# A graph kernel's edge loop: the order in which SyncE issues the index and attribute loads of a visit

## The chip, the cores and the metric

The kernel runs on one core of one Trainium2 chip. The metric is the device time of one execution in microseconds (us); lower is better.

## The reference

The inputs are 6,250 nodes with 256 features each, 200,000 edges (`src`, `dst`, sorted by `dst`), 64 attributes and a weight for every edge. A first graph layer with four heads is added to x and normalised. The second layer is where the change lies; with its layer norm and its six weight matrices it computes:

```
x_norm = layernorm(x, ln_g, ln_b)
q = x_norm @ Wq.T + bq;  k = x_norm @ Wk.T + bk;  v = x_norm @ Wv.T + bv
dk = silu(edge_attr @ Wdk.T + bdk)          # 200000 x 256
dv = silu(edge_attr @ Wdv.T + bdv)
attn = sum(q[dst] * k[src] * dk, axis=1)
attn = silu(attn) * cosine_cutoff(edge_weight)
msg  = v[src] * dv * attn[:, None]
agg  = segment_sum(msg, dst)                # 6250 x 256
out  = layernorm(x + (x + agg @ Wo.T + bo))
```

## The kernel before

Ahead of the edge stage the kernel writes q into a table `q_tab` and k and v side by side into a table `kv_tab`, both in DRAM. `edge_stage` then takes the edges in 98 blocks of 2,048. A block is 16 tiles of 128 edges, in 4 groups (0 to 3) of 4 tiles (`GROUP`); groups 0 and 1 are the first half, 2 and 3 the second. A block is visited once for every window of 128 destination nodes that it touches; here the trace has 98 visits. The last stage, `output_stage`, multiplies the sums by Wo and normalises.

Each engine has a loop of its own over the visits, written by hand; semaphores with counts held in registers tie them together. In one visit:

- SyncE loads the attributes of each group (`load_attr(c, t)`, two DMAs of 128 KB, once VectorE has done with that group's attributes of the visit before: `low_ready[c]`), the indices of each half (`load_idx(half, t)`, 4 KB, once `idx_free[half]` says that its buffer is free), the q rows of the window (`q_next`, 256 KB), and it stores the sums of the visit before (`store_sums`, 128 KB) and loads the prior sums of a window (`load_prior`, 128 KB). `load_prior` first waits for the store just issued to have landed (`stored`), because it may read the same rows.
- GpSimd gathers k and v by index: 16 indirect DMAs of 128 rows x 2 KB, numbered k0 to k15 (`gather_half(0)` issues k0 to k7, `gather_half(1)` k8 to k15). After the third gather of a half it waits until every gather of the other half has landed (`FREED = 3`), and then raises `idx_free` of that other half. So the first half's index buffer is released between k10 and k11, and the second half's between k2 and k3 of the following visit.
- ScalarE rounds the attributes (`round_attr`), applies silu to the gates, scales the one-hot matrices (`weigh`), and in step 1 of a visit takes over the q rows (`take_window`: it waits for `q_landed` and copies `q_next` to `q_win`).
- TensorE computes gates, spreads q rows over edges (`gather_q`), and sums messages (`segment_sum`).
- VectorE multiplies the gathered rows by the gates (`gate_rows`), makes the dot products, takes the low part of the attributes (`low_attr`), and in step 3 adds the window's sums to the prior ones (`take_sums`, which waits for `prior_landed` and `stored`).

A step c of ScalarE, TensorE and VectorE handles several groups at once: attributes of group c, gates of group c-1, gathered rows of group c-2, weights of group c-3 (`slot`).

Of the kernel before, what the change touches and what calls it, by code (L numbers as in the profile page):

```python
# [805 lines left out]
def edge_stage(nc, shared):  # L806
# [10 lines left out]
    with nc.cleanup_on_exit(), ExitStack() as ctx:  # L817
# [37 lines left out]
        def visits(eng, t):  # L855
            return eng.value_load(walk[0:1, 0, bass.ds(t, 1)], min_val=1, max_val=-(-N // P))
# [4 lines left out]
        def window_row(eng, first, r):  # L861
            return nc.s_assert_within(first + r * P, 0, NP - P,
                                      skip_runtime_bounds_check_because="a window starts at or below the largest dst")
# [12 lines left out]
        with nc.Block() as block:  # L876
            @block.sync
            def _(sp):
                visit = Visits(sp, "sp_e", "prev prev2 now16 next16")
                row_before, row_before2 = sp.alloc_register("sp_row_before"), sp.alloc_register("sp_row_before2")  # L880
                sp.reg_mov(row_before, 0)
                sp.reg_mov(row_before2, 0)

                def load_attr(c, t):
                    sp.wait_ge(go, 1)
                    sp.wait_ge(low_ready[c], visit.prev)
                    part = attr_groups[bass.ds(t * (GROUPS * R) + c * R, R), :]
                    sp.dma_start(attr[0:R, c, :], part).then_inc(attr_landed[c], 16)
                    sp.dma_start(attr[R:P, c, :], part).then_inc(attr_landed[c], 16)

                def load_idx(half, t):
                    sp.wait_ge(go, 1)
                    sp.wait_ge(idx_free[half], visit.prev)
                    sp.dma_start(idx[:, half * HALF:(half + 1) * HALF],
                                 src_tiles[:, bass.ds(t * BLOCK_TILES + half * HALF, HALF)]).then_inc(idx_landed[half], 16)

                def rows_of(register):
                    row = nc.s_assert_within(sp.snap(register), 0, NP - P,
                                             skip_runtime_bounds_check_because="it is a window's first row")
                    return sum_tab[bass.ds(row, P), :]  # L900

                def store_sums(taken, register):
                    sp.wait_ge(go, 1)
                    sp.wait_ge(sums_ready, taken)
                    sp.dma_start(rows_of(register), sums[:]).then_inc(stored, 16)

                def load_prior(register):

                    sp.wait_ge(go, 1)
                    sp.wait_ge(stored, visit.now16)  # L910
                    sp.dma_start(prior[:], rows_of(register)).then_inc(prior_landed, 16)

                with sp.Fori(0, BLOCKS) as t:
                    n = visits(sp, t)
                    node = sp.value_load(walk[0:1, 1, bass.ds(t, 1)], min_val=0, max_val=N - 1)
                    with sp.Fori(0, n) as r:
                        load_attr(0, t)
                        load_attr(1, t)
                        load_idx(0, t)
                        load_attr(2, t)  # L920
                        load_attr(3, t)
                        sp.wait_ge(go, 1)
                        sp.wait_ge(q_ready, visit.prev)
                        sp.dma_start(q_next[:], q_tab[bass.ds(window_row(sp, node, r), P), :]).then_inc(q_landed, 16)
                        store_sums(visit.prev2, row_before2)
                        load_idx(1, t)
                        load_prior(row_before)
                        sp.reg_mov(row_before2, row_before)
                        sp.reg_mov(row_before, window_row(sp, node, r))
                        visit.step()  # L930
                store_sums(visit.prev2, row_before2)
                load_prior(row_before)
                store_sums(visit.prev, row_before)
                sp.wait_ge(stored, visit.next16)
                sp.sem_inc(all_stored, 1)
# [521 lines left out]
```

## Time and profile before

| | us |
|---|---|
| median of 3 runs | 2580.59 |
| lowest, highest | 2577.64, 2597.78 |
| the profiled execution, its own time | 2602.45 |
| its span, first to last instruction | 2600.4 |

Busy shares of the span: TensorE 87%, VectorE 83%, ScalarE 74%, GpSimd 65%. The page's 40 slices of the span show an even level from the sixth slice to the thirty-eighth: that is the edge stage, whose gathers start at 298.0 us and end at 2498.6 us. Everything else takes about 400 us. Times in timelines are microseconds from the start of the span.

### The profile page before, as it was taken

What the parts mean: (1) busy time and instruction counts of PE and PEld (TensorE: products, weight loads), DVE (VectorE), ACT (ScalarE), POOL (GpSimd) and SP (SyncE); (2) the same over time, 40 slices, a digit from 0 to 9 for tenths busy, and PEclk for the clock granted to TensorE, in tenths of its full rate; (3) what the DMA queues carried; (4) which work ended last, traced back from release to release, by engine and by line L of the source; (5) the groups of instructions that cost most, each with busy time, mean ns of one, the idle gap of its engine ahead of it and who ended that gap; (6) DMA issues with size and microseconds to landing.
All of it is one profiled execution on the core that took longest, in us unless ns stands there. A gap on an engine that the chain in (4) does not pass through costs nothing. (4 is left out here: it accounts for less than half of the span.)

```text
span 2600.4 us, 50519 instructions
## 1 busy us (share of the span) xinstructions
PE 2271.2 (87%) x12110; PEld 1836.1 (71%) x12110; DVE 2151.1 (83%) x6172; ACT 1933.2 (74%) x4100; POOL 1683.7 (65%) x1791
## 2 busy tenths in 40 slices
PE   6588899998999899989999899989888999989976
PEld 5354577777777777777777777777777777777765
DVE  5378688888888888888888888888888888888867
ACT  4466677777877787778777788777777787778846
POOL 1476466666666666666666676666666676667761
PEclk9799899999999999999999999999999999999998
DMA  9575688888888888888888888888888888888862
GB/s 296 122 194 170 212 251 256 259 261 255 257 257 260 255 257 252 258 251 255 261 257 261 255 262 262 256 253 258 256 253 252 259 260 254 254 255 262 260 218 99
DMA packets 319094, 636.12 MB, mean 245 GB/s; under 512 B 83484, under 2 KB 140944, under 8 KB 319064
## 3 DMA queue, kind: packets, MB, share of 16 engines
q0 software_dynamic: 129840, 418.60, 52.8%
q1 hardware_dynamic: 188232, 214.41, 27.7%
q10 hardware_dynamic: 992, 2.79, 0.3%
q8 instruction: 10, 0.16, 0.0%
q14 instruction: 20, 0.16, 0.0%
HBM read 576.86 MB, written 58.74 MB: 244 GB/s over the span
## 5 line engine op out<-in xcount | busy, mean ns | idle before, releaser
L946 POOL DMA_INDIRECT e_kv<-kv_tab,e_idx x1568 | 1505.6, 960 | 696.8 <-issue 453.0
L1146 DVE TENSOR_TENSOR e_gated<-e_kv,e_gate_ps 128x1024 f32<-128x1024 f32 x788 | 957.7, 1215 | 292.0 <-DMA e_kv<-kv_tab,e_idx 289.8
L1074 ACT ACTIVATE e_gate_ps<-e_gate_ps 128x1024 f32<-128x1024 f32 x786 | 793.9, 1010 | 395.8 <-PE e_gate_ps L1007 388.8
L1006 PE MATMUL e_gate_ps<-wd_hi_lo,high 128*128 128x512 f32 x1572 | 711.6, 453 | 206.7 <-DVE e_gated L1146 204.7
L994 PE MATMUL e_sum_ps<-e_gated,weighed_hot 128*128 128x256 f32 x3168 | 815.7, 380 | 15.1 <-issue 12.9
L994 PEld LDWEIGHTS e_sum_ps<-e_gated,weighed_hot 128*128 128x128 f32 x3168 | 572.4, 190 | 94.5 <-issue 13.7
L1007 PE MATMUL e_gate_ps<-wd_bias,low 128*128 128x512 f32 x1572 | 620.2, 395 | 0.0
L1156 DVE CUSTOM_DVE_ANT_0 e_gated<-e_gated,e_q_ps 128x256 f32<-128x256 f32 x1576 | 590.3, 409 | 1.8 <-PE e_q_ps L1026 1.7
L1090 ACT ACTIVATE weighed_hot<-hot,e_attn 128x128 f32<-128x128 bf16 x1580 | 517.1, 401 | 80.9 <-DVE e_attn L1166 80.6
L1006 PEld LDWEIGHTS e_gate_ps<-wd_hi_lo,high 128*128 128x128 f32 x1572 | 295.3, 188 | 333.3 <-issue 205.3
L1025 PE MATMUL e_q_ps<-q_win,hot_t 128*128 128x256 f32 x1572 | 404.4, 288 | 1.7
L1026 PE MATMUL e_q_ps<-q_win,hot_t 128*128 128x256 f32 x1572 | 395.9, 282 | 0.0
L1007 PEld LDWEIGHTS e_gate_ps<-wd_bias,low 128*128 128x128 f32 x1572 | 297.0, 189 | 40.1
L1025 PEld LDWEIGHTS e_q_ps<-q_win,hot_t 128*128 128x128 f32 x1572 | 296.9, 189 | 39.1 <-DVE e_dot L1156 21.1
L1026 PEld LDWEIGHTS e_q_ps<-q_win,hot_t 128*128 128x128 f32 x1572 | 297.9, 189 | 17.4
L1178 DVE TENSOR_TENSOR low<-e_attr,high 64x512 fp32r<-64x512 f32 x392 | 265.4, 677 | 0.0
L1069 ACT CAST high<-e_attr 128x512 fp32r<-128x512 f32 x392 | 239.7, 611 | 0.0
L1097 ACT CAST hot_t<-e_hot_ps 128x512 fp32r<-128x512 bf16 x392 | 223.0, 569 | 0.0
L1014 PEld LDWEIGHTS e_hot_ps<-ident_bf,hot 128*128 128x128 bf16 x1568 | 133.0, 114 | 50.3
L1173 DVE TENSOR_TENSOR hot<-iota,e_place 128x512 bf16<-128x512 bf16 x392 | 162.9, 416 | 0.2 <-ACT weighed_hot L1090 0.2
L1014 PE MATMUL e_hot_ps<-ident_bf,hot 128*128 128x128 bf16 x1568 | 151.5, 219 | 0.0
L1156 DVE DVE_READ_ACCUMULATOR2_ANT e_dot<- 128x1 f32 x1576 | 121.0, 77 | 0.0
(157 smaller groups left out, 1475.5 us busy)
## 6 DMA issues: line engine op xcount, KB each, us to landing
e_attr<-attr_groups_dram SPq DMA_DIRECT2D x784, 128.0 KB, 4.7
e_kv<-kv_tab,e_idx POOLq DMA_INDIRECT x1568, 5.3
e_q_next<-q_tab SPq DMA_DIRECT2D x98, 256.0 KB, 5.1
sum_tab<-e_sums SPq DMA_DIRECT2D x100, 128.0 KB, 5.3
e_prior<-sum_tab SPq DMA_DIRECT2D x99, 128.0 KB
kv_tab<-l_kv_out SPq DMA_DIRECT2D x49, 256.0 KB, 3.8
q_tab<-l_q_out SPq DMA_DIRECT2D x49, 256.0 KB, 3.4
sum_tab<-zeros SPq DMA_DIRECT2D x10, 640.0 KB, 5.9
```

The source lines that it names most:

```text
L946: pool.indirect_dma_start(kv[:, k, :], None, kv_tab, bass.IndirectOffsetOnAxis(ap=idx[:, k:k + 1], axis=0)).then_inc(kv_landed[k // G][k % ...
L994: last = nc.tensor.matmul(sum_ps[:, 0:H], weighed_hot[:, c % 2, k, :], gated[:, c * G + k, H:2 * H], start=(c == 0 and k == 0), stop=(c == ...
L1006: nc.tensor.matmul(gate_ps[:, k, :], high[:, s % 2, cols], wd_hi_lo[:], start=True, stop=False)
L1007: last = nc.tensor.matmul(gate_ps[:, k, :], low[:, s % 2, cols], wd_bias[:], start=False, stop=True)
L1014: last = nc.tensor.transpose(hot_ps[:, k, :], hot[:, c, :, k], ident_bf[:])
L1025: nc.tensor.matmul(q_ps[:, k, :], hot_t[:, s % 2, k, :], q_win[:, 0:H], start=True, stop=False)
L1026: last = nc.tensor.matmul(q_ps[:, k, :], hot_t[:, s % 2, k, :], q_win[:, H:2 * H], start=False, stop=True)
L1074: nc.scalar.activation(gate_ps[:, 2 * p:2 * p + 2, :], gate_ps[:, 2 * p:2 * p + 2, :], ACT.Silu).then_inc(silu_ready[s][p], 1)
L1090: last = nc.scalar.activation(weighed_hot[:, s % 2, k, :], hot[:, s, :, k], ACT.Copy, scale=attn[:, s * G + k:s * G + k + 1])
L1146: nc.vector.tensor_tensor(gated[:, pair(s, p), :], kv[:, pair(s, p), :], gate_ps[:, 2 * p:2 * p + 2, :], ALU.mult).then_inc(gated_ready[s] ...
L1156: last = nc.vector.tensor_tensor_reduce(rows, rows, q_ps[:, k, :], 1.0, 0.0, ALU.mult, ALU.add, dot[:, s * G + k:s * G + k + 1])
L1178: nc.vector.tensor_tensor(low[0:R, c % 2, :], attr[0:R, c, :], high[0:R, c % 2, :], ALU.subtract).then_inc(low_ready[c], 1)
```

## The change

In SyncE's visit the first half's index load goes from third to first place. The second half's index load goes from behind the store of the sums to between the attribute loads of group 1 and group 2. No instruction is added or removed, and no wait changes.

```
                     with sp.Fori(0, n) as r:
+                        load_idx(0, t)
                         load_attr(0, t)
                         load_attr(1, t)
-                        load_idx(0, t)
+                        load_idx(1, t)
                         load_attr(2, t)
                         load_attr(3, t)
                         sp.wait_ge(go, 1)
                         sp.wait_ge(q_ready, visit.prev)
                         sp.dma_start(q_next[:], q_tab[bass.ds(window_row(sp, node, r), P), :]).then_inc(q_landed, 16)
                         store_sums(visit.prev2, row_before2)
-                        load_idx(1, t)
                         load_prior(row_before)
```

The instruction lists of TensorE, VectorE, ScalarE and GpSimd are the same in both kernels. On SyncE (an ISA row is the wait or register work ahead of a DMA) the head of a visit differs so, with `-` for before and `+` for the change:

```order
 L916 UNCONDITIONAL_BRANCH
-L888 ISA
-L888 DMA e_attr<-attr_groups_dram 64x512
-L889 DMA e_attr<-attr_groups_dram 64x512
-L888 ISA
-L888 DMA e_attr<-attr_groups_dram 64x512
-L889 DMA e_attr<-attr_groups_dram 64x512
 L894 ISA
 L894 DMA e_idx<-src_tiles_dram 128x8
```

The four attribute DMAs of groups 0 and 1 no longer stand ahead of the first half's index load. On SyncE in the middle of the visit, around the second half's index load:

```order
-L924 ISA
-L924 DMA e_q_next<-q_tab 128x512
-L898 ISA
-L905 DMA sum_tab<-e_sums 128x256
 L894 ISA
 L894 DMA e_idx<-src_tiles_dram 128x8
+L888 ISA
+L888 DMA e_attr<-attr_groups_dram 64x512
+L889 DMA e_attr<-attr_groups_dram 64x512
```

The q load and the store stood ahead of that index load; attribute loads follow it now. On SyncE at the end of the visit, ahead of the load of the prior sums:

```order
+L925 ISA
+L925 DMA e_q_next<-q_tab 128x512
+L898 ISA
+L905 DMA sum_tab<-e_sums 128x256
 L898 ISA
 L911 DMA e_prior<-sum_tab 128x256
```

The q load and the store have moved behind the second half's index load and two groups' attributes, and the load of the prior sums now follows the store directly.

## Rows read from the trace of the kernel before

**Rows 1.** The page, part 1: busy time and share of each engine.

```profile
PE 2271.2 (87%) x12110; PEld 1836.1 (71%) x12110; DVE 2151.1 (83%) x6172; ACT 1933.2 (74%) x4100; POOL 1683.7 (65%) x1791
```

**Rows 2.** Waits, all engines: who waited for whom, us in total, times, longest.

```profile
DVE e_gated L1146 <- DMA e_kv<-kv_tab,e_idx: 289.8, 287, 2.8
POOL e_kv L946 <- DMA e_kv<-kv_tab,e_idx: 241.7, 177, 2.3
```

**Rows 3.** Timeline of GpSimd, k3 and k11: start, duration, [idle before, releaser].

```profile
302.07 0.95 POOL L946 DMA_INDIRECT e_kv<-kv_tab,e_idx  x1 [0.30 <-issue]
...
313.33 0.95 POOL L946 DMA_INDIRECT e_kv<-kv_tab,e_idx  x1 [1.48 <-DMA e_kv<-kv_tab,e_idx]
...
1010.95 0.94 POOL L946 DMA_INDIRECT e_kv<-kv_tab,e_idx  x1 [1.38 <-DMA e_kv<-kv_tab,e_idx]
...
1022.02 0.95 POOL L946 DMA_INDIRECT e_kv<-kv_tab,e_idx  x1 [1.34 <-DMA e_kv<-kv_tab,e_idx]
```

**Rows 4.** The same timeline in the last visit, k11.

```profile
2493.63 0.95 POOL L946 DMA_INDIRECT e_kv<-kv_tab,e_idx  x1 [0.30 <-issue]
```

**Rows 5.** Timeline of SyncE's DMA queue, one visit from its first-half index load.

```profile
1010.43 0.34 SPq L894 DMA_DIRECT2D e_idx<-src_tiles_dram  x1
1011.03 0.49 SPq L888 DMA_DIRECT2D e_attr<-attr_groups_dram  x1
...
1013.84 0.35 SPq L924 DMA_DIRECT2D e_q_next<-q_tab  x1
1014.43 0.36 SPq L905 DMA_DIRECT2D sum_tab<-e_sums  x1
1021.50 0.34 SPq L894 DMA_DIRECT2D e_idx<-src_tiles_dram  x1
1022.09 0.33 SPq L911 DMA_DIRECT2D e_prior<-sum_tab  x1
1024.91 0.52 SPq L888 DMA_DIRECT2D e_attr<-attr_groups_dram  x1
```

**Rows 6.** Waits of SyncE's DMA queue: the load of prior sums; columns as in Rows 2.

```profile
SPq L910 <- DMA sum_tab<-e_sums: 4.6, 2, 2.6
```

**Rows 7.** The page, part 6: DMA issues; the last number is us to landing.

```profile
e_attr<-attr_groups_dram SPq DMA_DIRECT2D x784, 128.0 KB, 4.7
...
e_q_next<-q_tab SPq DMA_DIRECT2D x98, 256.0 KB, 5.1
sum_tab<-e_sums SPq DMA_DIRECT2D x100, 128.0 KB, 5.3
```

**Rows 8.** Timelines, SyncE's then GpSimd's, where an index load landed last.

```profile
605.47 0.35 SPq L894 DMA_DIRECT2D e_idx<-src_tiles_dram  x1
...
609.00 0.95 POOL L946 DMA_INDIRECT e_kv<-kv_tab,e_idx  x1 [0.30 <-DMA e_idx<-src_tiles_dram]
```

**Rows 9.** Timeline of ScalarE: attributes of group 0, then the window's q rows.

```profile
1014.14 0.61 ACT L1069 CAST high<-e_attr 128x512 fp32r<-128x512 f32 x1
...
1022.97 0.61 ACT L1080 CAST q_win<-e_q_next 128x512 fp32r<-128x512 f32 x1
```

**Rows 10.** Timeline of VectorE: a wait for gathered rows, and the sums.

```profile
1011.90 0.41 DVE L1186 TENSOR_TENSOR e_sums<-e_sum_ps,e_prior 128x256 f32<-128x256 f32 x1
...
1019.49 1.22 DVE L1146 TENSOR_TENSOR e_gated<-e_kv,e_gate_ps 128x1024 f32<-128x1024 f32 x1 [1.66 <-DMA e_kv<-kv_tab,e_idx]
```

**Rows 11.** Windows: one visit; length, each engine's busy time, TensorE's clock, DMA share.

```profile
1010.40:1033.00 22.60, 20.53 (x117) 16.92 (x115) 19.40 (x56) 17.87 (x38) 15.36 (x16) 1.00 0.85 256
```

**Rows 12.** Windows (columns as in Rows 11) after a gather landed 3 us late.

```profile
1162.00:1164.00 2.00, 0.28 (x5) 0.12 (x3) 0.92 (x1) 0.23 (x1) 1.64 (x2) 1.00 0.79 201
1164.00:1166.00 2.00, 1.64 (x7) 1.39 (x8) 1.81 (x8) 1.52 (x5) 1.45 (x2) 0.82 1.04 299
1166.00:1168.00 2.00, 2.00 (x9) 1.86 (x9) 0.28 (x1) 1.81 (x4) 1.40 (x2) 0.50 0.98 324
1168.00:1170.00 2.00, 1.88 (x7) 1.14 (x6) 2.00 (x7) 0.00 (x0) 1.05 (x2) 0.82 0.78 246
```

More of the change, by code:

```diff
@@ L916, in _ @@
                     with sp.Fori(0, n) as r:
+                        load_idx(0, t)
                         load_attr(0, t)
                         load_attr(1, t)
-                        load_idx(0, t)
+                        load_idx(1, t)
                         load_attr(2, t)
@@ L925, in _ @@
                         store_sums(visit.prev2, row_before2)
-                        load_idx(1, t)
                         load_prior(row_before)
```

## The prediction

> **What bounds the kernel now.** Read the busy shares first: TensorE 87% and VectorE 83% look like the bound [rows 1]. The table of waits says otherwise: VectorE waited 289.8 us for gathered rows, and GpSimd, which issues the gathers, waited 241.7 us, 177 times and so 1.37 us each, for gathers to land [rows 2]. GpSimd's timeline shows the beat. A gather starts every 1.25 us (0.95 busy, 0.30 issue [rows 4]), except at k11 (1010.95) and k3 (1022.02), where GpSimd idles for 1.38 and 1.34 us because it must see the other half landed [rows 3]. In that timeline the median idle of 98 visits is 1.46 us ahead of k11 and 1.23 us ahead of k3 (the first ones at 313.33 and 302.07, the last k11 at 2493.63 [rows 3, 4]); the floor is 0.30. A visit is then 16 x 1.25 + 1.16 + 0.93 = 22.1 us, 22.48 with some longer pauses. 97 visits of that are the edge stage. VectorE is busy 19.4 us of a 22.6 us visit [rows 11] and idles only for gathered rows, as at 1019.49 [rows 10]. So GpSimd sets the pace, and the others have some 3 us to spare in every visit.
>
> Call A the release of the first half's index buffer and B that of the second half's. SyncE answers A at 1010.43 and B at 1021.50, 0.52 us ahead of k11 and k3 [rows 3, 5]. It issues nothing between 1014.43 and 1021.50 [rows 5], so these two events time everything that it issues.
>
> **What moves, and what it costs.** No instruction is added, so the cost is where each DMA now stands to A and B. Intervals between issues are those of today.
>
> After A, SyncE issues the index load, groups 0 and 1 (0.6 to 3.4 us later), then waits for B. After B: the index load, groups 2 and 3 at B + 0.6 to 3.0, q at B + 3.4, the store at B + 4.0 (as today behind A: 1010.43, 1011.03, 1013.84, 1014.43 [rows 5]), and the prior load only when the store has landed, 5.3 us later [rows 7], at B + 9.3. Today that landing wait cost 4.6 us in 2 visits [rows 6]; now it is met in every one. From the prior load to the next visit's first DMA takes 2.8 us (1022.09 to 1024.91 [rows 5]), so SyncE is ready for the next A at B + 12.2. A visit is 22.6 us [rows 11] and B comes 11.1 us behind A, so the next A comes 11.5 us behind B. The first index load is thus some 0.7 us late. It is not needed before k0, five gathers behind k11, 6.8 us after A. The index load at 605.47 had landed when k0 went at 609.00 [rows 8], so it takes 3.5 us or less: over 2 us to spare. Cost nothing; if the cover went (a landing over 7 us), GpSimd would wait for the excess.
>
> Who reads later than today: (1) **the q rows.** take_window runs at 1022.97 [rows 9], on rows issued at 1013.84. They will be issued at 1021.50 + 3.4 = 1024.9 and land 5.1 us later [rows 7], at 1030.0: 7.0 us late. ScalarE is in order, so weigh, copy_hot and the silu behind it wait, TensorE waits for q_win, and VectorE for both. This is a real stall, but is it paid in every visit? No: it closes no loop with GpSimd. GpSimd needs only that a buffer's rows of the visit before are gated: those of k12 and k13 are gated at 1019.49 to 1020.7 [rows 10], and k12 goes out again one gather behind k11 of the next visit, at 1010.95 + 22.6 + 1.25 = 1034.8. That is 14 us of room, so GpSimd runs on, with 7 us left. The three engines slide 7 us behind the gathers once; from then on the rows have landed when VectorE comes, its waits of about 3.0 us a visit go, and a wait of about 3 us for q takes their place. Paid once, at the end: 7.0 us less about 0.6 of row waits in the last visit, **+6.5 us**. (2) **Group 0's attributes.** Today read at 1014.14 [rows 9]; with issue at 1011.0 to 1012.3 and 4.7 us to landing [rows 7] they are there at 1017, 2.5 to 3 us late. But the slide has moved the reader by at least 4 us, to about 1018: nothing. Group 2 (issued from 1022.1, there at about 1027.5, its reader two of four steps of 5.6 us behind group 0's, so at about 1026 today) is covered likewise. (3) **The prior sums**: landed at about B + 14.5 = 1036, wanted at 1034.3 (a period after 1011.90 [rows 10]) plus 5 us of slide: nothing.
>
> **The gain** is in the two landing pauses, because what queues around k7 and k15 changes. The last visit shows the price: no next visit's attributes are loaded beside it, and ahead of k11 the idle is the bare 0.30 [rows 4], not 1.46. So the pauses are made by SyncE's traffic. k7 and k15 go out four gathers behind k3 and k11, at 1027.1 and 1016.0. Today k7 starts 2.2 us behind the first of four attribute DMAs (1024.91), and k15 5 us behind the first of a burst of attributes, q and store (1011.03) [rows 5]. In the change k7 has ahead of it exactly the burst that k15 has today: 1.46 goes to 1.23, **-0.23**. And k15 has only the attributes, begun 5 us ahead, without 384 KB of q and store: between 0.30 and 1.23, I take the middle, 0.77, **-0.46**. Together -0.69 x 97 = -67 us. The gathers then come closer together over the same DMA work (share 0.85 now [rows 11], 0.88 then), which lengthens landings; I take off a third: -45 us. Sum: -45 + 6.5 = **-38 us**. Bounds: k15's pause to the floor and nothing given back, -1.16 x 97 + 6.5 = -106; no pause changed, +6.5.
>
> The Trainium skill ("DMA: Bandwidth & Descriptors", the section on issuing engines not being separate DMA queues) says that DMAs of all issuers run on the same 16 engines and interleave. The same page, under queues, rings and completion order, has each engine go round the queues packet by packet; a gather would then wait only for its share of a burst and not for all of it, and by that alone the size of the burst ahead would matter less than that it overlaps the gather. By the first view the change is worth -67 us before the loss, by the second k15's pause goes down more surely than k7's, which stays: about -45.
>
> The profiled execution took 2602.45 us, 21.9 above the median 2580.59; nothing in the change bears on that distance, so I take the 38 us off both: 2564 for a profiled execution, **2542 us** for the median.
>
> **Rivals.**
> *Nothing but the slide.* If landing depends on the DMA share and not on order, both pauses stay and only +6.5 remains: 2587. For it: the traffic of a visit is the same. Against it: the 0.30 of the last visit, though there a whole visit's loads are missing.
> *The clock, ending slower.* The wait for q gathers TensorE's stops into one of about 2.6 us a visit. The trace has one like it: TensorE busy only 0.28 us of 1162 to 1164, and the granted clock then fell to 0.82, 0.50 and 0.82 in the next three stretches of 2 us, that is 3.4 us at 1.2 instead of 2.4 GHz [rows 12]. That takes 1.7 us of TensorE's work; a visit of the three engines grows from 19.4 to 21.1 us, still under GpSimd's 22.1. It decides from 2.7 us lost per visit. At twice the stretch seen, 3.4 us, a visit is 22.8 instead of 22.48: +31 + 6.5 = 2618. As the stop shrinks when the engines fall behind, I hold this unlikely. The skill ("TensorE: Matmul & The Clock Gate", on oscillation in real kernels) describes kernels that drop to the low clock in every turn of a loop because of a DMA wait in each; this trace shows the fall after one such wait. By that page the clock falls here in most visits, with the result of this rival at worst.
> *SyncE becomes the bound.* The store's landing is on its path; if it took 8 us instead of 5.3, index loads would be 1 us late: about +60, 2640. The store stands behind the same burst as today, so I give it little.
> *Full gain*, 2475 to 2510.
>
> **How the numbers follow.** Chances: the forecast (gain of 20 to 65) 0.47; full gain 0.12; slide only, with little gain, 0.28; clock 0.08; SyncE 0.05. The likeliest gives 2542. The range goes to 2500 below, about where -0.23 and -0.70 a visit without loss lead, and to 2600 above, which takes in the slide alone and part of the clock case. Within 1%, about what a measurement tells from no change, ends at 2554.8, a gain of 26, so part of the forecast falls in it: faster 0.52, same 0.35, slower 0.13.
>
> **What would show it.** The q_win copy about 8.5 to 9 us behind B's index load, waiting for q_next or its landing; VectorE's waits for e_kv nearly gone; SyncE waiting at the prior load in all visits, about 300 to 500 us in total; GpSimd's idle ahead of k11 near 1.2 and ahead of k3 near 0.8; visits of 21.7 to 22.1 us; a granted clock below 1.00 in some stretches. I am wrong if the pauses stay or grow, if GpSimd waits for e_idx or for gated rows, or if ScalarE waits for attributes.

## The result, and the profile after

The changed kernel took 2550.08 us in the median of 10 runs (2542.93 to 2574.53) against 2592.75 us of the kernel before in 10 runs beside it: a ratio of 0.9853, 95% interval 0.9823 to 0.9884. The profiled execution took 2546.95 us. The forecast was 2542 us from a median of 2580.59 in 3 runs, a ratio of 0.985; the absolute time came out 8 us higher because the kernel before, over 10 runs, took 12 us more than in those 3.

The page's part 1, answering to [rows 1], gives GpSimd's busy time; part 5 gives its gathers: busy time and mean ns of one, then idle time before them and its main releaser.

```profile
PE 2252.4 (88%) x12110; PEld 1867.3 (73%) x12110; DVE 2154.0 (85%) x6172; ACT 1925.6 (76%) x4100; POOL 1704.1 (67%) x1791
...
L946 POOL DMA_INDIRECT e_kv<-kv_tab,e_idx x1568 | 1531.7, 977 | 605.8 <-issue 459.1
```

In the kernel before the same part 5 row reads:

```profile
L946 POOL DMA_INDIRECT e_kv<-kv_tab,e_idx x1568 | 1505.6, 960 | 696.8 <-issue 453.0
```

This pair is the account of the edge loop. GpSimd's idle time fell by 91.0 us and its gathers became 26.1 us longer: 65 us less. The span fell by 55.2 us, from 2600.4 to 2545.2: first to last gather takes 64.4 us less (2200.6 to 2136.2), the work behind the last gather 6.2 us more (101.8 to 108.0), and the first gather starts at 301.1 instead of 298.0.

The table of waits, all engines (columns as in rows 2; the last row answers to its last):

```profile
PEld e_q_ps L1025 <- issue: 204.9, 94, 5.1
ACT q_win L1080 <- DMA e_q_next<-q_tab: 195.7, 92, 5.0
DVE hot L1173 <- ACT weighed_hot L1090: 174.7, 88, 4.8
...
POOL e_kv L946 <- DMA e_kv<-kv_tab,e_idx: 125.7, 112, 1.9
```

VectorE's 289.8 us of waiting for gathered rows [rows 2] have left the table. ScalarE waits for q instead, and TensorE and VectorE behind it; GpSimd's waits for landings fell from 241.7 to 125.7 us. SyncE's queue (as rows 6) now waits for the store in every visit:

```profile
SPq L893 <- POOLq L964: 603.4, 102, 7.9
SPq L910 <- DMA sum_tab<-e_sums: 487.7, 99, 6.0
```

One visit in timelines of the changed kernel: SyncE's queue (as rows 5), from B's index load, then ScalarE's copy of the q rows (as rows 9).

```profile
1001.65 0.34 SPq L894 DMA_DIRECT2D e_idx<-src_tiles_dram  x1
...
1005.03 0.35 SPq L925 DMA_DIRECT2D e_q_next<-q_tab  x1
1005.63 0.35 SPq L905 DMA_DIRECT2D sum_tab<-e_sums  x1
1011.88 0.34 SPq L911 DMA_DIRECT2D e_prior<-sum_tab  x1
1014.71 0.35 SPq L894 DMA_DIRECT2D e_idx<-src_tiles_dram  x1
```

```profile
1010.86 0.62 ACT L1080 CAST q_win<-e_q_next 128x512 fp32r<-128x512 f32 x1 [2.64 <-DMA e_q_next<-q_tab]
```

The q rows are copied 9.2 us behind B's index load, the prior load goes out when the store has landed, 6.2 us behind it, and the first index load follows 13.1 us behind B's. GpSimd's timeline, k11 and then k3 (as rows 3):

```profile
1013.80 0.95 POOL L946 DMA_INDIRECT e_kv<-kv_tab,e_idx  x1 [1.60 <-DMA e_kv<-kv_tab,e_idx]
...
1024.45 0.95 POOL L946 DMA_INDIRECT e_kv<-kv_tab,e_idx  x1 [0.57 <-issue]
```

Over 98 visits the median idle is 1.12 us ahead of k11 (1.46 before) and 0.61 ahead of k3 (1.23); a visit takes 21.81 us on average (22.48). TensorE's clock, in windows as in rows 12, around the wait for q at 1010.86:

```profile
1008.00:1010.00 2.00, 1.24 (x9) 0.72 (x6) 2.00 (x6) 0.22 (x1) 1.40 (x2) 1.00 0.93 318
1010.00:1012.00 2.00, 0.43 (x2) 0.46 (x3) 0.32 (x1) 1.14 (x4) 1.69 (x2) 0.85 1.06 402
1012.00:1014.00 2.00, 2.00 (x10) 1.91 (x10) 0.66 (x2) 2.00 (x6) 0.40 (x2) 0.50 0.80 236
1014.00:1016.00 2.00, 2.00 (x9) 1.61 (x8) 2.00 (x7) 0.70 (x3) 1.69 (x2) 0.80 0.60 182
```

TensorE stood still for some 2.3 us and the granted clock fell to half (1.2 GHz) for about 3.4 us, as in rows 12. Its mean over the execution is 0.962 after 0.980. In windows of 2 us laid over the edge stage the granted clock falls below 1.00 in 26 separate places, where the kernel before has 3; that is about 99 us at the low level instead of 11.

### The profile page after: what moved, and what is told of

It is laid out like the page before. It is cut to its first block and busy times, and to the rows that moved or that the text cites. A ratio compares the mean times of both kernels' runs of the same rounds, so it can differ in the third digit from the quotient of the medians.

```text
span 2545.2 us, 50519 instructions
## 1 busy us (share of the span) xinstructions
PE 2252.4 (88%) x12110; PEld 1867.3 (73%) x12110; DVE 2154.0 (85%) x6172; ACT 1925.6 (76%) x4100; POOL 1704.1 (67%) x1791
## 5 line engine op out<-in xcount | busy, mean ns | idle before, releaser
L946 POOL DMA_INDIRECT e_kv<-kv_tab,e_idx x1568 | 1531.7, 977 | 605.8 <-issue 459.1
L994 PE MATMUL e_sum_ps<-e_gated,weighed_hot 128*128 128x256 f32 x3168 | 837.0, 387 | 15.1 <-issue 12.9
L1006 PE MATMUL e_gate_ps<-wd_hi_lo,high 128*128 128x512 f32 x1572 | 739.0, 470 | 0.0
L994 PEld LDWEIGHTS e_sum_ps<-e_gated,weighed_hot 128*128 128x128 f32 x3168 | 587.0, 195 | 99.0 <-issue 13.7
L1025 PE MATMUL e_q_ps<-q_win,hot_t 128*128 128x256 f32 x1572 | 415.6, 294 | 168.2 <-issue 168.2
L1025 PEld LDWEIGHTS e_q_ps<-q_win,hot_t 128*128 128x128 f32 x1572 | 302.0, 192 | 227.7 <-issue 204.9
L1026 PE MATMUL e_q_ps<-q_win,hot_t 128*128 128x256 f32 x1572 | 403.3, 286 | 0.0
L1006 PEld LDWEIGHTS e_gate_ps<-wd_hi_lo,high 128*128 128x128 f32 x1572 | 301.9, 192 | 48.1
L1007 PEld LDWEIGHTS e_gate_ps<-wd_bias,low 128*128 128x128 f32 x1572 | 302.6, 192 | 46.9
L1026 PEld LDWEIGHTS e_q_ps<-q_win,hot_t 128*128 128x128 f32 x1572 | 304.6, 194 | 12.4
L1178 DVE TENSOR_TENSOR low<-e_attr,high 64x512 fp32r<-64x512 f32 x392 | 266.1, 679 | 0.0
L1080 ACT CAST q_win<-e_q_next 128x512 fp32r<-128x512 f32 x98 | 60.5, 618 | 195.9 <-DMA e_q_next<-q_tab 195.7
```

The lines of the kernel that those rows point to most:

```text
L946: pool.indirect_dma_start(kv[:, k, :], None, kv_tab, bass.IndirectOffsetOnAxis(ap=idx[:, k:k + 1], axis=0)).then_inc(kv_landed[k // G][k % ...
L994: last = nc.tensor.matmul(sum_ps[:, 0:H], weighed_hot[:, c % 2, k, :], gated[:, c * G + k, H:2 * H], start=(c == 0 and k == 0), stop=(c == ...
L1006: nc.tensor.matmul(gate_ps[:, k, :], high[:, s % 2, cols], wd_hi_lo[:], start=True, stop=False)
L1007: last = nc.tensor.matmul(gate_ps[:, k, :], low[:, s % 2, cols], wd_bias[:], start=False, stop=True)
L1025: nc.tensor.matmul(q_ps[:, k, :], hot_t[:, s % 2, k, :], q_win[:, 0:H], start=True, stop=False)
L1026: last = nc.tensor.matmul(q_ps[:, k, :], hot_t[:, s % 2, k, :], q_win[:, H:2 * H], start=False, stop=True)
```

## The experiments

Two theories were put to the test. **Queue theory**: the pauses ahead of k3 and k11 bound the edge loop, and they are as long as k15 and k7 take to land behind what SyncE issued just before. **Slide theory**: the gain comes from the computing engines running behind the gathers, so that they no longer stop for them. Pauses below are medians over the visits in GpSimd's timeline (the floor is 0.30 us), visits are means; ratios are to the kernel before, run beside them.

| kernel | pause k3 | pause k11 | visit | median us | ratio (95%) |
|---|---|---|---|---|---|
| before | 1.23 | 1.46 | 22.48 | 2583 to 2593 beside the others | 1 |
| the change | 0.61 | 1.12 | 21.81 | 2550.1 | 0.9853 (0.9823 to 0.9884) |
| first index load leads, alone | 3.17 | 0.30 | 23.77 | 2719.7 | 1.0517 (1.0494 to 1.0540) |
| second index load up, alone | 0.30 | 0.45 | 22.33 | 2581.6 | 0.9986 (0.9969 to 1.0002) |
| change, q ahead | 1.01 | 0.30 | 21.54 | 2506.9 | 0.9694 (0.9671 to 0.9717) |
| before, q copy waits | 1.22 | 1.50 | 22.44 | 2598.9 | none |
| change, 256 KB more behind A | 1.35 | 0.92 | 22.38 | 2600.7 | 1.0059 (1.0040 to 1.0079) |
| change, 256 KB more behind B | 0.88 | 1.54 | 22.45 | 2606.0 | 1.0077 (1.0049 to 1.0105) |
| attributes sooner behind B | 1.07 | 0.30 | 21.81 | 2536.2 | 0.9818 (0.9790 to 0.9847) |
| q ahead, wait one gather later | (0.65 at k4) | (0.30 at k12) | 20.95 | 2458.6 | 0.9508 (0.9484 to 0.9532) |
| before, wait one gather later | (0.65 at k4) | (0.30 at k12) | 21.08 | 2462.0 | 0.9528 (0.9510 to 0.9546) |
| q ahead, wait two gathers later | (0.30 at k5) | (0.30 at k13) | 20.78 | 2439.2 | 0.9422 (0.9396 to 0.9448) |

The traces also hold the semaphore updates of each DMA, and so the time from a gather's start to its landing (the last update); the numbers here are medians over 98 visits. In the kernel before k7 lands after 5.35 us and k15 after 5.05, in the change after 4.95 and 4.59. With the first index load leading alone they are 3.80 and 6.99, with q ahead 4.03 and 4.93. In all kernels that wait after the third gather, a pause above 0.5 us is the landing less 3.8 to 4.1 us: k7's 5.35 goes with 1.46 ahead of k11, k15's 6.99 with 3.17 ahead of k3, and where a landing took 4.03 us or less the pause is at the floor.

### One half of the change: the first index load leads

```
+                        load_idx(0, t)
                         load_attr(0, t)
                         load_attr(1, t)
-                        load_idx(0, t)
                         load_attr(2, t)
```

> One half of the change: the first half's index load leads the visit, the second half's stays behind the store. After A (release of the first index buffer) SyncE now issues index, four groups of attributes, q and store; after B only index and prior. Queue theory (the pauses ahead of k3 and k11 are set by what SyncE issues in the 5 us ahead of k15 and k7): idle ahead of k11 falls from 1.46 to 0.3 to 0.6 us, idle ahead of k3 rises from 1.23 to 1.4 to 2.0 us; a visit 21.7 to 22.2 us, time 0.975 to 0.995 of before. Slide theory (the gain comes from VectorE, ScalarE and TensorE running 7 us behind the gathers, since q lands late): q is early here, so there is hardly a slide (2 to 3 us, from group 0's attributes) and the pauses stay near 1.46 and 1.23; time 0.995 to 1.00.

Measured: 1.0517 of before, 5% slower where the queue theory expected 0.5 to 2.5% faster and the slide theory no loss: both had the time wrong. The table of waits and GpSimd's timeline at k3:

```profile
POOL e_kv L946 <- DMA e_kv<-kv_tab,e_idx: 316.3, 175, 4.0
```

```profile
1009.83 0.94 POOL L946 DMA_INDIRECT e_kv<-kv_tab,e_idx  x1 [3.08 <-DMA e_kv<-kv_tab,e_idx]
```

Both pauses moved the way of the queue theory, k11's to the floor and k3's to 3.17 us, but k3's rose by 1.94 us where I expected 0.2 to 0.8. Eight attribute DMAs, q and the store all follow A now, ahead of k15 or beside its landing, and k3's pause has no upper limit, while k11's can give back only what it had above the floor (1.16 us). Half of the change costs 132 us; the whole gains 43.

### The other half: the second index load moves up

```
                         load_idx(0, t)
+                        load_idx(1, t)
                         load_attr(2, t)
...
                         store_sums(visit.prev2, row_before2)
-                        load_idx(1, t)
```

> The other half of the change: the second half's index load moves up in front of group 2's attributes, the first half's stays behind groups 0 and 1. Attributes of groups 2 and 3, q and store follow B as in the change; groups 0 and 1 of the next visit follow the landing of the store at about B + 12.4 to 15.2 and the first index load stands behind them. Queue theory: idle ahead of k11 as in the change (1.1), ahead of k3 0.6 to 0.9, but the first index load lands at B + 18 to 19, about 0.5 to 1 us after k0 wants it, so waits for e_idx appear ahead of k0 and shorten the pause at k3: a visit 21.8 to 22.4 us, time 0.98 to 1.00. The q_win copy is late as in the change. Slide theory: the slide is whole, so the gain is that of the change, 0.985, with pauses of 0.6 and 1.1.

Measured: 0.9986, interval 0.9969 to 1.0002, in the range of the queue theory. The pauses nearly went (0.30 and 0.45, where 0.6 to 0.9 and 1.1 were expected), but GpSimd's timeline has a new one ahead of k0, in "issue":

```profile
1024.46 0.94 POOL L946 DMA_INDIRECT e_kv<-kv_tab,e_idx  x1 [1.84 <-issue]
```

k0 starts 2.85 us behind k15 in the median instead of 1.25, so the late index load costs 1.6 us, more than the 0.5 to 1 expected. That it is the index load is seen from its semaphore: behind two groups of attributes it lands 4.81 us after its issue (2.01 in the kernel before), and in 95 of 98 visits k0 is the next gather to start, some 0.7 us later. The slide is whole here (ScalarE waits 218.2 us for q) and yet the kernel is no faster, which speaks against the slide theory.

### The change with q ahead of the second index load

```
                         load_attr(1, t)
+                        sp.wait_ge(go, 1)
+                        sp.wait_ge(q_ready, visit.prev)
+                        sp.dma_start(q_next[:], q_tab[bass.ds(window_row(sp, node, r), P), :]).then_inc(q_landed, 16)
                         load_idx(1, t)
                         load_attr(2, t)
                         load_attr(3, t)
-                        sp.wait_ge(go, 1)
-                        sp.wait_ge(q_ready, visit.prev)
-                        sp.dma_start(q_next[:], q_tab[bass.ds(window_row(sp, node, r), P), :]).then_inc(q_landed, 16)
                         store_sums(visit.prev2, row_before2)
```

> The change with the q load moved ahead of the second half's index load, so that it is issued about 3.4 us after A as before and lands before ScalarE wants it. Queue theory: 256 KB move from the burst ahead of k7 to the one ahead of k15; idle ahead of k3 0.7 to 1.0 (0.61 in the change), ahead of k11 0.8 to 1.0 (1.12), a visit stays 21.8 us; the slide of 6 us and the low clock stretches go (clock 0.98), time 3 to 8 us below the change, ratio to before 0.980 to 0.985. Slide theory: with q on time the gain goes; pauses near 1.2 and 1.4, ratio 0.995 to 1.00.

Measured: 0.9694, a further 43 us below the change, where the queue theory expected 3 to 8 and the slide theory that the gain would go. The slide theory falls. The queue theory had the direction at both pauses, but expected 0.8 to 1.0 us ahead of k11 where 0.30 came, and no shorter visit. Waits of this kernel, all engines:

```profile
ACT high L1069 <- DMA e_attr<-attr_groups_dram: 227.7, 154, 3.6
DVE e_gated L1146 <- DMA e_kv<-kv_tab,e_idx: 150.6, 206, 2.2
...
POOL e_kv L946 <- DMA e_kv<-kv_tab,e_idx: 80.2, 77, 2.1
```

With q out of the burst ahead of k7, k11's pause went from 1.12 to the floor, and k3's rose by only 0.40. The gathers took 984 ns instead of 977, and a visit is 0.27 us shorter in all, 26 us of the loop, and the work behind the last gather is back at 102.1 us, 6 less. The other 9 us of the two profiles' difference (2545.2 to 2503.9) lie ahead of the first gather (301.1 and 292.2), where no instruction differs; that start ranged from 283.4 to 301.1 over the traces, which I leave open. The mean clock is 0.981 again. Late q and the low clock did not reach the gathers through their buffers: in the change GpSimd waits for gated rows once, for 0.3 us. Whether they act on the landings was not separated.

### The slide alone

The kernel before, its loads untouched; take_window also waits for the prior sums:

```
                     act.wait_ge(q_landed, visit.now16)
+                    act.wait_ge(prior_landed, visit.now16)
```

> The kernel before with one wait added and no DMA moved: ScalarE takes over the window's q rows only when the prior sums have landed, about 4 to 5 us after B, so TensorE, ScalarE and VectorE slide 3 to 5 us behind the gathers. Queue theory: SyncE's traffic stands as before, so the pauses stay at 1.46 and 1.23 and a visit at 22.4 to 22.5 us; time 2 to 5 us above before, ratio 1.000 to 1.003. Slide theory: about half of the change's gain appears, ratio 0.990 to 0.995, with shorter pauses.

Measured: 2598.86 us in the median of 12 runs beside 2587.3; eleven of them lie at 2587 to 2602 and one at 2547.61, so there is no interval. That median is 0.4% above the kernel before, where the queue theory expected at most 0.3%. The profile decides: the slide is there, and the pauses (1.22 and 1.50) and the visit (22.44 us) are those of before.

```profile
ACT q_win L1081 <- DMA e_prior<-sum_tab: 148.5, 97, 2.9
...
DVE e_gated L1147 <- DMA e_kv<-kv_tab,e_idx: 136.0, 122, 2.4
```

```profile
POOL e_kv L946 <- DMA e_kv<-kv_tab,e_idx: 235.6, 172, 2.5
```

VectorE's waits for rows were halved and nothing was gained, because GpSimd's 235.6 us stayed. The one run at 2547.61 remains unexplained.

### 256 KB more, in either half

The change plus one load of q rows a visit into a spare buffer, once behind A, as here, and once behind B, with the same three lines below `load_idx(1, t)`; the lines for the buffer, its semaphore and the last wait for it are not shown:

```
                         load_attr(1, t)
+                        sp.wait_ge(go, 1)
+                        sp.wait_ge(extra_landed, visit.now16)
+                        sp.dma_start(extra[:], q_tab[bass.ds(window_row(sp, node, r), P), :]).then_inc(extra_landed, 16)
                         load_idx(1, t)
```

> The changed kernel with one more load of 256 KB in each visit, into a buffer that nobody reads, issued after group 1's attributes, so ahead of k15. It adds work and leaves none out. Queue theory as it now stands (a pause is what the landing of k15 or k7 exceeds the floor by, so traffic is free only as long as it stays under the floor): idle ahead of k3 rises from 0.61 to 1.0 to 1.2 us (moving q there made it 1.02), idle ahead of k11 stays near 1.1; a visit grows by 0.4 to 0.7, time 40 to 70 us above the change, about the kernel before. If the place does not matter and only the total does, this run and its twin with the load behind B come out alike.

> The changed kernel with the same extra load of 256 KB in each visit, but issued right behind the second half's index load, so ahead of groups 2 and 3, q, the store and k7, in the half that is already the fuller. Queue theory: idle ahead of k11 rises from 1.12 to 1.9 to 2.2 us (taking q away from there lowered it by 0.8), idle ahead of k3 stays near 0.6 or falls; a visit grows by 0.8 to 1.2, time 80 to 115 us above the change, clearly worse than the twin with the load behind A. If only the total matters, both come out alike, at +40 to +70.

Measured: 2600.7 and 2606.0 us, 51 and 56 above the change; the profiled execution with the load behind A was its fastest, 13 us under the median. The pauses answer to the place, k3 by 0.74 us for the load behind A (0.27 for the one behind B), k11 by 0.42 for the load behind B (and -0.20 for the one behind A). But behind B I expected 80 to 115 us; the visit grew by 0.57 and 0.64 us and the two cases are nearly alike. So the expectation for the load behind B was wrong, and the rival that only the total matters is right for this pair: with both pauses above the floor, the load costs about the same in either half. Moving q, which leaves the total as it is, did change the time, and there one pause came to the floor; so I read that the place decides where one pause is at the floor.

### The same bursts, but sooner

`load_idx(0)`, groups 0 and 1, q, store; then `load_idx(1)`, prior, groups 2 and 3:

```
+                        load_idx(0, t)
                         load_attr(0, t)
                         load_attr(1, t)
-                        load_idx(0, t)
-                        load_attr(2, t)
-                        load_attr(3, t)
...
                         load_idx(1, t)
                         load_prior(row_before)
+                        load_attr(2, t)
+                        load_attr(3, t)
```

> What follows A and B in size is that of the kernel before (A: index, four attribute DMAs, q, store; B: index, prior sums, four attribute DMAs), but the attributes behind B start at B + 1.2 instead of B + 3.4, and are groups 2 and 3. So the size of the bursts is kept and only the distance to k7 changes. Queue theory: idle ahead of k3 stays at 1.2 us, idle ahead of k11 falls from 1.46 to 0.3 to 0.7; a visit 21.5 to 21.9 us, time 0.970 to 0.982 of before, with no q wait and a clock of 0.98. If the size alone sets the pause, idle ahead of k11 stays near 1.4 and the time within 0.5% of before.

Measured: 0.9818, visit 21.81 us, pauses 1.07 and 0.30, as the queue theory expected and not as if the size alone counted. The attributes start 1.2 us behind B instead of 3.4, and k7 lands in 4.03 us instead of 5.35.

### The wait one gather later, and two

In the version with q ahead, then in the kernel before, and with 5 in the version with q ahead:

```
-                FREED = 3
+                FREED = 4
```

> The version with q ahead of the second index load (0.969 of before), and GpSimd waits for the other half's gathers one gather later, ahead of k4 and k12 instead of k3 and k11 (FREED = 4). The landing then has 1.25 us more. Queue theory: the idle of 1.0 us ahead of k3 becomes 0.3 to 0.4 ahead of k4, and that of 0.3 ahead of k11 stays at the floor, so a visit falls from 21.54 by 0.4 to 0.7 us, unless SyncE's later start or the index loads take some back; time 0.945 to 0.957 of before. If gathers are instead bound by the DMA engines' total, the idle comes back as longer gathers or waits elsewhere and the ratio stays at 0.965 to 0.970.

> The kernel before, SyncE's order untouched, with GpSimd's wait for the other half's gathers one gather later (ahead of k4 and k12, FREED = 4). If the pauses for landing gathers are what bounds the edge loop, they shrink here without any change of the order of loads: idle of 1.23 and 1.46 becomes about 0.3 and 0.4 to 0.6 ahead of k4 and k12, less a part that comes back because SyncE's bursts also start 1 us later to k7 and k15; a visit 20.9 to 21.6 us, time 0.94 to 0.975 of before. If the order of SyncE's loads gained in some other way (fewer stalls of the three computing engines), the ratio stays above 0.985.

> The version with q ahead and FREED = 4 (0.951 of before) with FREED = 5: the wait stands ahead of k5 and k13. The remaining pause of 0.4 us a visit goes, but the index loads are released one gather later, with three gathers or 3.8 us before the rows are wanted while an index load takes up to 3.5 us, and attributes are issued later while ScalarE already waits 315 us for them. If the index loads still land in time: a visit 20.5 to 20.9 us, 0.935 to 0.95; if index or attribute loads become the bound: 0.95 to 0.97, with waits of GpSimd for e_idx or longer ones of ScalarE for e_attr.

Measured: 0.9508, 0.9528 and 0.9422, all in the expected ranges, though the pause left at k4 is 0.65 us in both kernels with 4, where 0.3 to 0.4 and about 0.3 were expected. GpSimd's waits for landings in the kernel before with this one number changed (241.7 in rows 2), then the waits of ScalarE in the version with 5:

```profile
POOL e_kv L946 <- DMA e_kv<-kv_tab,e_idx: 21.1, 36, 1.3
```

```profile
ACT high L1069 <- DMA e_attr<-attr_groups_dram: 291.8, 151, 4.0
```

With SyncE's order untouched, a gather more of room takes 1.4 us off a visit: the pauses were the bound, shown without any change in the order of the loads. With 5 the visit, 20.78 us, is close to 16 x 1.25 = 20.0. It is the fastest version run. Of the 0.78 us left, gathers of 980 instead of 950 ns make 0.5 and a pause of 0.51 us on average ahead of k0, against the floor of 0.30, makes 0.2; in 46 of 98 visits k0 is the next gather to start once its index load has landed. ScalarE's waits for attributes are long (291.8 us), but no run shows that they hold up the gathers.

## Why the prediction was right

**What bounds the kernel**: GpSimd's gathers with their two pauses. Shown twice, by the slide that gained nothing and by the wait one gather later that gained 4.7%.

**The gain** was expected from the pauses: 1.46 to 1.23 and 1.23 to 0.77, -0.69 us a visit or -67 us, less a third. Measured 1.12 and 0.61, and 91 us less idle; the direction and the larger share for k3 were right and both sizes too small. k7 was to have the burst of k15 and so its pause of 1.23 us, and it had 1.12; why it is less is open. The term that was wrong in kind is the loss of 22 us put down to longer landings: landings became shorter, 5.35 to 4.95 us for k7 and 5.05 to 4.59 for k15. 26 us did come back, but as longer gathers on GpSimd (960 to 977 ns), so that this term came out near its size by luck. The net of the loop was -64 instead of -45, in a profiled execution whose own time fell by 55.5 us instead of 38. So the mis-sized term is the two pauses, -91 instead of -67. The medians fell by only 42.7: that this lies so near to 38 is luck too, because the profiled execution before stood 9.7 us above its median of 10 runs and the one after 3.1 us below, where the prediction took that distance to stay. Nor does such a reckoning of pauses carry far: for the half change 1.4 to 2.0 us was expected at k3 and 3.17 came.

**The slide** came as written: q copied 9.2 us behind B's index load (forecast 8.5 to 9), VectorE's row waits gone, paid once, 6.2 us against 6.5 at the end of the loop. No wait for group 0's attributes or the prior sums appeared.

**SyncE's chain**: the store landed after 6.2 us instead of 5.3, so SyncE was back 13.1 us behind B in the visit shown, not 12.2. That left k0 untouched: it starts 5.4 us behind its index load.

**The rivals.** Slide only: refuted. SyncE as the bound: not in the change, but it is what eats the gain of the second half alone. The clock: it fell to half after TensorE's stop of 2.3 us shown above, and stayed at 1.00 in the next visit, where the stop was 1.25 us (ahead of 1033.82); its price stayed under the room that the three engines have. One of the runs, with a mean clock of 0.836, took 2574.53 us, which suggests that the price can reach the end; it has no trace. The Trainium skill ("TensorE: Matmul & The Clock Gate", on oscillation in real kernels) describes a fall in every turn of a loop with a DMA wait in each. The trace agrees only in part: the clock falls in 26 places in 98 visits, and the prediction's reading of that page, a fall in most visits, did not come true. The attributes that came sooner let k7 land in time with the same bytes ahead, so overlap counts, and the extra loads show that the bytes count too. The Trainium skill ("DMA: Bandwidth & Descriptors", on queues, rings and completion order) has each engine take the queues in turn, packet by packet. The result with the sooner attributes agrees with that, but the prediction's use of it, that k7's pause would stay, missed: it fell by 0.34 us.

## What to carry to other kernels

When a producer stops until transfers have landed, look at what its neighbours put into the same DMA engines in the microseconds before the last of those transfers, and move or spread that; then ask whether the wait can stand one transfer later, which here gained three times as much as the whole reordering (4.7% against 1.5%). A pause at its floor takes some traffic for nothing and one above it pays, so the halves of a reordering don't add up (+5.2% and -0.1% gave -1.5%). A transfer that arrives late for a consumer with slack on its side is paid once, not in each turn.

## What the runs showed of the hardware

A gather's own time on GpSimd is not constant: 960 ns on average in the kernel before, 977 in the change, 999 with the attributes sooner behind B; single ones took up to 1.48 us. The traces do not put this down to SyncE's loads: in the change, gathers that run beside an issue of SyncE take 976 ns and the others 978. They do show another neighbour. Gathers beside VectorE's `low_attr` (L1178) take 974 ns against 954 for the others in the kernel before, 1017 against 958 in the change, and 1104 against 951 with the attributes sooner. One such pair there, VectorE's row and then GpSimd's:

```profile
1001.32 0.68 DVE L1178 TENSOR_TENSOR low<-e_attr,high 64x512 fp32r<-64x512 f32 x1
1001.43 1.40 POOL L946 DMA_INDIRECT e_kv<-kv_tab,e_idx  x1 [0.30 <-issue]
```

No run moved `low_attr` by itself, so this is a coincidence in time and not a cause shown.

And a stall comes back by count. In the kernel before, seven gathers start 4.5 to 5.4 us behind the one ahead, at 595.95, 877.10, 1159.24 us and so on, 2.3 to 3.1 us more than is usual at their place. They stand exactly 200 gathers apart, always at k3 or k11, and in the change the same seven are late by 2.0 to 2.7 us, now 273 us apart instead of 282. With GpSimd's wait one gather later, in the kernel before and with q ahead, no gather at these places, nor the one behind it, is late by more than 0.8 us, so some 19 of the 121 us that this gains over the kernel before are these stalls. What comes back every 200 gathers stays open.
